# GpSimd scales the halves of the first heads, and attention's scores get a third buffer

## What was changed

The multiply of `own` by the row of gains goes from VectorE, where it stood in step 4, to GpSimd, in step 5 of the same heads. The four banks of scores become six: a third buffer takes the two banks that served only the turned rows at the start and the end of attention and the mixture. The buffer of a step is found by counting on through the heads, (2h + j) mod 3, since eight steps leave two over three. TensorE waits for the exponentials of three steps before, not two. At attention's end the first two turned tiles wait for the last exponentials but one, since they now stand in the third buffer of scores. The making of the queries' parts is as it was.

```diff
@@ -190,6 +190,10 @@
 
     OWN_AT, OWN_HEADS = 4, 6
     assert heads == OWN_AT + OWN_HEADS * FIRST + 4
+
+    def scores_of(h, j, own_step):
+
+        return scores[(2 * (OWN_AT + own_step[1] if own_step else h) + j) % 3]
 
     def over_heads(eng, slot):
 
@@ -358,6 +362,13 @@
             nc.gpsimd.tensor_tensor(pt_lo[2 * parity + half][:, :, keys, :], pt[2 * parity + half][:, :, keys, :],
                                     as_f32(hi[half][q][:]), ALU.subtract).then_inc(s_ptlo, 1)
 
+        def scale_own(t, b):
+            pool.wait_ge(s_own_in, t * 32 + (b * 16 + 16))
+            pool.wait_ge(s_gain_in, t * 32 + (b * 16 + 16))
+            half = own[:, b * BANK:(b + 1) * BANK].rearrange("p (j a c) -> p a j c", j=HALF, c=SB)
+            nc.gpsimd.tensor_tensor(half, half, gain_row[:].rearrange("p (a c j) -> p a j c", j=HALF, c=SB),
+                                    ALU.mult).then_inc(s_scaled, 1)
+
         def add_residual(t, b):
             half = own[:, b * BANK:(b + 1) * BANK]
             pool.wait_ge(s_scaled, t * 2 + (b + 1))
@@ -383,6 +394,8 @@
                     low_queries(1, 1)
                 if j == 7 and not last:
                     low_values(h, parity)
+                if j == 5 and r in (1, 3):
+                    scale_own(t, r // 2)
                 if j == 5 and r in (2, 4):
                     add_residual(t, r // 2 - 1)
                 if j == 1 and r == 5:
@@ -445,11 +458,11 @@
             act.dma_start(v_nat[parity][:], ctx_t[rows_of(h), SPLIT * P:].rearrange("p (b d) -> p b d", d=P)
                          ).then_inc(s_vn_in, 16)
 
-        def exps(s, j, b):
+        def exps(s, j, b, scored):
             act.wait_ge(s_max, s + 1)
             if not (isinstance(s, int) and s < 2):
                 act.wait_ge(s_blocks, s - 1)
-            nc.scalar.activation(probs[j % 2][:], scores[j % 2][:], ACT.Exp, bias=neg_max[:, j:j + 1],
+            nc.scalar.activation(probs[j % 2][:], scored[:], ACT.Exp, bias=neg_max[:, j:j + 1],
                                  accum_out=row_sum[b][:, j:j + 1]).then_inc(s_exp, 1)
 
         def queries(h, b):
@@ -500,7 +513,7 @@
             known = isinstance(h, int)
             more = not (known and h + 2 >= heads)
             for j in range(JB):
-                exps(n + j, j, parity)
+                exps(n + j, j, parity, scores_of(h, j, own_step))
                 if j == 3 and not first:
                     gains(h - 1, 1)
                 if j == 7:
@@ -567,10 +580,10 @@
     def tensor(pe):
         mm = nc.tensor.matmul
 
-        def score_products(s, j, h, b):
-
-            if not (isinstance(s, int) and s < 2):
-                pe.wait_ge(s_exp, s - 1)
+        def score_products(s, j, h, b, scored):
+
+            if not (isinstance(s, int) and s < 3):
+                pe.wait_ge(s_exp, s - 2)
             queries = slice(j * P, (j + 1) * P)
             begins = isinstance(h, int) and h == 0
             for i, (q, k) in enumerate(((q_hi, k_hi), (q_hi, k_lo), (q_lo, k_hi))):
@@ -588,7 +601,7 @@
                 elif j == 0:
                     pe.wait_ge(s_qlo, h + 1)
                 for c in range(2):
-                    last = mm(scores[j % 2][:, c * BANK:(c + 1) * BANK], q[b][:, queries],
+                    last = mm(scored[:, c * BANK:(c + 1) * BANK], q[b][:, queries],
                               k[b][:, c * BANK:(c + 1) * BANK], start=(i == 0), stop=(i == 2))
             last.then_inc(s_scores, 1)
 
@@ -628,6 +641,9 @@
             pe.wait_ge(s_f_in[u // 2], 16)
             if u >= 2:
                 pe.wait_ge(s_lo, u - 1)
+            else:
+
+                pe.wait_ge(s_exp, heads * JB - 1)
             for i in range(4):
                 block = u % 2 * 4 + i
                 ins = pe.transpose(first_turned[u % 2][:, i, :], first_n[u // 2][:, block * P:(block + 1) * P],
@@ -636,7 +652,7 @@
 
         def slot(h, n, parity, first, last, own_step=None):
             for j in range(JB):
-                score_products(n + j, j, h, parity)
+                score_products(n + j, j, h, parity, scores_of(h, j, own_step))
                 attended_products(quarter_in(h, n, j, parity, LAG))
 
         pe.wait_ge(s_const, 4)
@@ -654,9 +670,9 @@
                 turn_first(JB - 1)
 
     def vector(dve):
-        def maxima(s, j):
+        def maxima(s, j, scored):
             dve.wait_ge(s_scores, s + 1)
-            nc.vector.tensor_reduce(neg_max[:, j:j + 1], scores[j % 2][:], AX_X, ALU.max,
+            nc.vector.tensor_reduce(neg_max[:, j:j + 1], scored[:], AX_X, ALU.max,
                                     negate=True).then_inc(s_max, 1)
 
         def blocks(t, j, h):
@@ -687,13 +703,6 @@
                 dve.wait_ge(s_gain, h * 2 + half - 1)
             nc.vector.reciprocal(inv_sum[half][:], row_sum[b][:, half * HALF:(half + 1) * HALF]).then_inc(s_inv, 1)
 
-        def scale_own(t, b):
-            dve.wait_ge(s_own_in, t * 32 + (b * 16 + 16))
-            dve.wait_ge(s_gain_in, t * 32 + (b * 16 + 16))
-            half = own[:, b * BANK:(b + 1) * BANK].rearrange("p (j a c) -> p a j c", j=HALF, c=SB)
-            nc.vector.tensor_tensor(half, half, gain_row[:].rearrange("p (a c j) -> p a j c", j=HALF, c=SB),
-                                    ALU.mult).then_inc(s_scaled, 1)
-
         def own_statistics(t, b):
             dve.wait_ge(s_added, t * 2 + (b + 1))
             nc.vector.bn_stats(own_stats[:, 6 * b:6 * b + 6], own[:, b * BANK:(b + 1) * BANK]).then_inc(s_own_stat, 1)
@@ -726,15 +735,13 @@
             for j in range(JB):
                 if j == 0 and r == 5:
                     dve.wait_ge(s_own_stat, t * 2 + 2)
-                maxima(n + j, j)
+                maxima(n + j, j, scores_of(h, j, own_step))
                 if j == 3 and not last:
                     dve.wait_ge(s_stat, h * 2 + 4)
                 if j == 0 and not first:
                     blocks(n - 1, JB - 1, h - 1)
                 elif j > 0:
                     blocks(n + j - 1, j - 1, h)
-                if j == 4 and r in (1, 3):
-                    scale_own(t, r // 2)
                 if (j, r) in ((4, 4), (7, 4)):
                     own_statistics(t, j // 7)
                 if j == 0 and r == 5:
@@ -1463,12 +1470,11 @@
         shared["s_att"] = [sem(f"s_att{b}") for b in range(2)]
         shared["s_w1_high"] = [sem(f"s_w1_high{k}") for k in range(len(shared["w1_high_loads"]))]
 
-        scores = shared["scores"] = [psum(f"scores{b}", [P, 2 * BANK]) for b in range(2)]
-        spare = [psum(f"spare{b}", [P, 4, P]) for b in range(2)]
+        scores = shared["scores"] = [psum(f"scores{b}", [P, 2 * BANK]) for b in range(3)]
         attended = shared["attended"] = [psum(f"attended{b}", [P, BANK]) for b in range(2)]
         halves = [slice(c * BANK, (c + 1) * BANK) for c in range(2)]
-        shared["turned"] = [tile[:] for tile in spare]
-        shared["spare"] = [tile[:].rearrange("p k n -> p (k n)") for tile in spare]
+        shared["spare"] = [scores[2][:, half] for half in halves]
+        shared["turned"] = [half.rearrange("p (k n) -> p k n", n=P) for half in shared["spare"]]
         shared["work"] = [scores[1][:, half] for half in halves]
         shared["lt_ps"] = scores[0][:, halves[0]]
         shared["y_ps"] = [tile[:] for tile in attended]
```

## What the kernel has to compute

```python
def xattn(q, k, v, gamma):            # q = layernorm(x), k = v = ctx; (4, 1024, 1024)
    B, Dq, Lq = q.shape
    qh = q.reshape(B, 8, Dq // 8, Lq)
    kh = k.reshape(B, 8, Dq // 8, Lk)
    vh = v.reshape(B, 8, Dv // 8, Lk)
    qk = jnp.einsum('bhdq,bhdl->bhql', qh, kh) / jnp.sqrt(Dq // 8)
    ret = jnp.einsum('bhql,bhdl->bhdq', softmax(qk), vh)
    return gamma * ret.reshape(B, Dv, Lq)

def ffn(x, U, V, W1, b1, W2, b2):
    h = relu(einsum('bsd,de->bse', x, W1) + b1)
    alpha = softmax(einsum('bse,ek->bsk', h, W2) + b2)
    uvx = einsum('kdr,bskr->bskd', U, einsum('krd,bsd->bskr', V, x))
    return einsum('bsk,bskd->bsd', alpha, uvx)

x = x + xattn(layernorm(x), ctx, ctx, gamma)
x = x + ffn(layernorm(x), U, V, W1, b1, W2, b2)
```

## The kernel as it stood

| | before |
|---|---|
| median of 3 runs | 1516.05 us (1514.84 to 1519.58) |
| the profiled execution | 1516.91 us, span 1515.1 us |
| granted TensorE clock, mean | 0.999 |
| TensorE busy in the span | 1481.8 us (98%) |
| VectorE busy | 1075.4 us (71%) |
| ScalarE busy | 823.3 us (54%) |
| GpSimd busy | 755.5 us (50%) |
| the DMA engines, mean rate | 224 GB/s |

### Profiler output for the unedited kernel

One profiled execution on the slowest core, in us unless ns is written; L12 is line 12 of the kernel. 1 busy time (PEld: TensorE's weight loads), 2 busy tenths in 40 slices (PEclk: granted clock), 3 DMA queues, 4 the chain that ended last, 5 costly groups with the idle time before them and its releaser, 6 DMA issues.

```text
span 1515.1 us, 20436 instructions
## 1 busy us (share of the span) xinstructions
PE 1481.8 (98%) x6212; PEld 1145.3 (76%) x6212; DVE 1075.4 (71%) x1303; ACT 823.3 (54%) x1264; POOL 755.5 (50%) x472
## 2 busy tenths in 40 slices
PE   6999999999999999999999999999999999999999
PEld 4777776777777677777767877778788887878877
DVE  7999998999999999999757645354464525545212
ACT  6888888889888889898763122111221212112110
POOL 3888997988889789888745201102011020200200
PEclk9999999999999999999999999999999999999999
DMA  6899999899999999999895553735637354463304
GB/s 189 260 273 295 301 283 279 286 281 295 285 282 284 289 294 290 288 288 277 248 371 186 178 208 116 234 120 189 204 115 245 119 203 163 140 221 125 111 1 139
DMA packets 144392, 339.17 MB, mean 224 GB/s; under 512 B 29456, under 2 KB 48912, under 8 KB 144336
## 3 DMA queue, kind: packets, MB, share of 16 engines
q1 hardware_dynamic: 126768, 290.83, 61.5%
q10 hardware_dynamic: 17568, 47.72, 9.1%
HBM read 136.88 MB, written 52.69 MB: 125 GB/s over the span
## 4 chain that ended last, share of the span: by engine, by line
PE 65%; DVE 12%; SPq 8%; issue 6%; DMA 5%; ACT 2%; ACTq 1%; POOL 0%; DVEq 0%; POOLq 0%
PE scores L1140 21%; PE attended L1189 10%; PE scores L591 10%; PE attended L620 7%; SPq L231 7%; PE spare L1171 6%; PE scores L1171 6%; DVE pb L668 5%; DMA pt<-pb 4%; DVE neg_max L659 4%; PE attended L623 3%; PE scores L1155 1%; PE scores L1158 1%; ACT probs L452 1%; ACT pt_hi L431 1%
## 5 line engine op out<-in xcount | busy, mean ns | idle before, releaser
L358 POOL TENSOR_TENSOR pt_lo<-pt,pt_hi 128x512 fp32r<-128x512 f32 x254 | 478.6, 1896 | 102.1 <-ACT pt_hi L431 100.2
L452 ACT ACTIVATE probs<-scores,neg_max 128x1024 f32<-128x1024 f32 x256 | 285.2, 1114 | 88.0 <-DVE neg_max L659 82.8
L668 DVE STREAM_TRANSPOSE pb<-probs 128x1024 f32<-128x1024 f32 x256 | 315.3, 1232 | 18.1 <-DMA pt<-pb 10.9
L659 DVE TENSOR_REDUCE neg_max<-scores 128x1 f32<-128x1024 f32 x256 | 309.0, 1207 | 19.3 <-PE scores L591 18.4
L591 PE MATMUL scores<-k_hi,q_hi 128*128 128x512 f32 x512 | 209.6, 490 | 20.9 <-ACT probs L452 19.7
L431 ACT ACTIVATE pt_hi<-pt 128x512 fp32r<-128x512 f32 (+1 forms) x256 | 214.1, 837 | 7.1 <-DMA pt<-pb 7.0
L1086 ACT ACTIVATE hidden<-scores,b_col 128x512 f32<-128x512 f32 x64 | 44.0, 687 | 314.8 <-PE scores L1140 314.8
L1035 POOL TENSOR_TENSOR rstd<-var_eps,minus_half 128x1 f32<-128x1 f32 x28 | 15.1, 549 | 396.0 <-DVE var_eps L1252 396.0
L1140 PE MATMUL scores<-nt_hi,w_hi 128*128 128x512 f32 x512 | 200.2, 391 | 1.3 <-DVE w_lo L1220 1.3
L1140 PE MATMUL scores<-nt_lo,w_hi 128*128 128x512 f32 x512 | 199.7, 390 | 0.0
L1140 PE MATMUL scores<-nt_hi,w_lo 128*128 128x512 f32 x512 | 199.4, 390 | 0.0
(11 more groups left out here) (114 smaller groups left out, 2609.9 us busy)
## 6 DMA issues: line engine op xcount, KB each, us to landing
pt<-pb SPq DMA_DIRECT2D x512, 256.0 KB, 5.3
attended_rows<-att_out SPq DMA_DIRECT2D x64, 256.0 KB, 5.3
result<-x SPq DMA_DIRECT2D x64, 256.0 KB, 4.2
out<-result SPq DMA_DIRECT2D x64, 256.0 KB, 3.0
k_raw<-in_ctx ACTq DMA_DIRECT2D x30, 512.0 KB, 5.5
x_raw<-in_x ACTq DMA_DIRECT2D x30, 512.0 KB, 6.4
first_n<-attended_rows SPq DMA_DIRECT2D x28, 512.0 KB, 4.3
gain_wide<-gains SPq DMA_DIRECT2D x28, 512.0 KB, 5.3
```

What stands on the lines that cost most here:

```text
L358: nc.gpsimd.tensor_tensor(pt_lo[2 * parity + half][:, :, keys, :], pt[2 * parity + half][:, :, keys, :], as_f32(hi[half][q][:]), ALU.subtr ...
L452: nc.scalar.activation(probs[j % 2][:], scores[j % 2][:], ACT.Exp, bias=neg_max[:, j:j + 1], accum_out=row_sum[b][:, j:j + 1]).then_inc(s_ ...
L659: nc.vector.tensor_reduce(neg_max[:, j:j + 1], scores[j % 2][:], AX_X, ALU.max, negate=True).then_inc(s_max, 1)
L668: nc.vector.transpose(pb[half][:, :, j % HALF, :], probs[j % 2][:]).then_inc(s_blocks, 1)
```

## On the chip

Run time stayed within half a per cent, down by 0.34%.

Over 20 runs of each, the changed kernel takes 1511.3 us (1507.3 to 1518.9) and the kernel before 1517.0 us (1512.2 to 1520.0): a ratio of 0.9966, 95% interval 0.9955 to 0.9977, or 5 us less (5.7 by the medians). The forecast was 17 us less. The profiled execution took 1509.69 us, with a span of 1507.9 us.

What follows compares the result with a forecast made beforehand. VectorE was taken to bound attention: 17.6 us of multiplies plus 17.4 us of score waits gave at best 35.0 us, 1481 us. Half kept gave 1516 - 17 = 1499 us, 8 times in 10 between 1484 and 1513 us.

Steps and rivals of the forecast that it cites:

- The side: Whole kernel: faster by over 0.3% with chance 0.82, within 0.3% 0.11, slower by over 0.3% 0.07.
- the place of the loss: Attention: VectorE's 10.0 us wait for gathers of the probabilities grows as VectorE quickens; DMA engines have 7 or 8% spare.
- The step that failed most: Attention: eight multiplies of 2.19 us leave VectorE, which hardly rests, taking at best 17.6 us off the time.
- The third buffer: Attention: TensorE begins a step's scores one exponential earlier; most of VectorE's 17.4 us wait for scores can go.
- The loss to the transfers: Attention: gathers keep DMA engines 92 and 93% busy, so VectorE's wait grows and not all of 35 us shows.
- the 18 us set aside for all losses together: Attention: the part of the 35.0 us gain not expected to show; half, 17 us, was expected to be kept.
- TensorE's full rows hide waits: Attention: TensorE's 95 and 96 us hold waits; two buffers of scores hold it to VectorE's pace.
- The strongest way to the slower side: Attention: GpSimd's multiply takes 4 us or more, delaying low parts past some 6 us lead; about 1523 us, slower chance 0.07.

## Review

### Why the prediction was wrong

- **The side was right, and the place of the loss was named.** The kernel became faster, VectorE's wait for gathers grew as was said, and GpSimd took the multiplies without becoming the limit. But 1499 us, 17 us less, was forecast, and 5 us came (ratio 0.9966, 0.9955 to 0.9977); the median of 1511.3 us lies at the slow end of the range of 1484 to 1513 us.
- **The step that failed most: that all of VectorE's 17.6 us of multiplies lay on the path**, since VectorE "hardly rests" around them. The two stretches on which that rested, with 92.0 and 94.5 us of work in 96, were the fullest of six; in the other four VectorE worked 88.9 to 90.8 us. The main cause of the small gain is that the time freed turned into waits of VectorE within the next three steps, for the gathers above all. With only the multiplies moved, the time was 1517.1 us against 1517.2 us, ratio 0.9999 (0.9984 to 1.0013). In the same eight heads the stretch from the transpose ahead of the multiply to the maximum behind the low part of the queries went from 9.38 to 9.20 us, 1.4 us in all, though a multiply of 2.19 us had left each: VectorE's wait for gathers in it rose by 1.12 us and its wait for scores by 0.62 us. With the third buffer in place, moving the multiplies gave 1.8 us (1513.1 to 1511.3 us); the stretch gave 2.1 us, and the wait for gathers in it rose by 1.48 us.
- **Without the gathers in the way the multiplies were still not worth 17.6 us.** With gathers of three quarters of the size and fewer products, VectorE waited 0.2 us for gathers, and moving the multiplies gave 3.4 us (1499.1 to 1495.7 us). There the freed time went into a wait for exponentials (0.74 us each), which come late because ScalarE makes the next head's queries just then (1.24 + 1.06 us), and into the low part of the queries, which took 1.83 us in place of 1.19.
- **The third buffer was mis-sized too.** Most of VectorE's 17.4 us of waits for scores was to become time won. 10.0 us of them went with both edits; the third buffer alone gave about 4 us (1513.1 us, ratio 0.9975). Between 40 and 768 us it took 12.6 us of VectorE's waits for scores away, and the wait for gathers rose from 10.0 to 17.4 us.
- **The loss to the transfers was named, but sized too small.** Both edits together raised the wait for gathers by 21.9 us, to 31.9 us, more than the 18 us set aside for all losses together. The transfers hold the changed kernel back: with loads of x and the context cut to an eighth, the changed kernel took 1503.0 us (ratio 0.9910), with the wait at 14.5 us. What waits is the round trip of a buffer: VectorE fills one of two halves, the gather reads it, and only then may it be overwritten. In one head the eight transfers of a half were issued from 309.4 to 317.4 us, and the transpose that overwrites it, ready 3.4 us earlier, began at 323.3 us. With gathers of three quarters of the size that wait was all but gone. For a head's time, though, short loads gave 0.24 us and short gathers 0.33 us, both with fewer products; how much is the round trip and how much the mere amount of transfers stays open. The Trainium skill, Perfetto Trace Analysis, section Optimizing Scalar/DVE Operations, says that moving work off a saturated VectorE may make sense, with the reservation that GpSimd and VectorE share a read port; the trace agrees in part: where the multiplies left, the low part of the queries took 1.24 us in place of 1.19 with nothing else changed and 1.83 us with the short gathers, so the port took back 0.05 to 0.64 us of each 2.19 us, and the waits above took most of the rest.
- **That TensorE's full rows hide waits was right.** Four products fewer in a head, 29 us in all, gave nothing (1513.1 us), with or without short loads (1502.0 against 1503.0 us). The new wait of TensorE for the queries' low part, 8.6 us in the row of its matmuls and 12.6 us in that of its weight loads for much the same stops, is no limit: without it the kernel took 1513.0 us.
- **The strongest way to the slower side did not come about.** That way was a multiply of 4 us or more on GpSimd, which would delay the low parts of the probabilities. GpSimd's multiply took 1.56 us, below the 2 to 4 us estimated.

What stays open is what sets the pace of 22.8 us a head when nothing waits for gathers. VectorE then works 90.6 to 92.5 us of 96 (168 to 648 us) and waits 24 us for exponentials in all (60 to 744 us); ScalarE's place for the queries was not moved in any run. The split of the 8 us of the short loads between a quicker issue (medians 0.92 and 0.85 us a transfer) and a quicker landing (5.4 and 4.8 us) was not tried apart either.

### What to carry to other kernels

The work taken from the fullest engine is not worth its duration if another wait stands ready behind it. A trace can warn of that beforehand: compare the same stretch of the timeline in the iterations that have the operation and in those that do not. Here the trace of the kernel before had both kinds, and their difference gave 5.9 us (9.38 and 8.64 us, eight times) where the row of the operation said 17.6. It was still too much: with the multiplies gone, the same eight heads waited 1.48 us each for the gathers in that stretch, the others 0.22 us, and the eight gave back 1.4 us in all. When the engine works 89 to 94 us of 96 and the transfers are busy over 90% of the time, look first at which wait comes next: here time freed on the engine came back as a wait for the buffer that the transfers still read.

### What the runs showed of the hardware

The low part of the queries on VectorE, a subtraction of two tiles of 128 x 1024, took 1.18 to 1.21 us in the eight heads of the kernel before where a multiply on VectorE ran ahead of it, and 1.55 us on average (1.19 to 1.73) in the other 22. The cause can be read from the times. In a head of the kernel with short gathers, GpSimd subtracted low probabilities from 273.66 to 274.97 us; VectorE's subtraction started at 274.23 and ended at 276.05 us, 1.08 us after GpSimd was done. In a head of the kernel before without a multiply it ended at 260.17 us, again 1.08 us after GpSimd's end at 259.09 us. With a multiply ahead, GpSimd was done at 281.91 us, before VectorE's start at 282.17 us, and the subtraction took 1.20 us. In all 30 heads of the kernel with short gathers the end came 1.07 to 1.09 us after that of the GpSimd operation that had begun first. So VectorE's subtraction waits for GpSimd's operation to end. It goes the other way as well: where GpSimd's next subtraction of low probabilities began during VectorE's, it ended 1.13 to 1.17 us after VectorE's end in both kernels, and took up to 1.64 us in the kernel before in place of 1.30. The Trainium skill, SBUF — State Buffer, section Who interferes with whom, says that a VectorE instruction with two inputs in SBUF contends with a GpSimd instruction that reads SBUF, and the trace agrees with it.

The permuted multiply of 128 x 512 took GpSimd 1.56 us and VectorE 2.19 us, while GpSimd's plain addition of the same size took 1.30 us, 0.26 us less than its permuted multiply. The Trainium skill, GPSIMD Engine Reference, section Engine selection, calls GpSimd about twice as slow as VectorE for elementwise operations with two inputs; for the permuted multiply of this case the measurement is the other way about. For operands in plain order the trace agrees: the one subtraction of the queries of 128 x 1024 that GpSimd makes took it 2.37 us, and VectorE takes 1.19 us for the same shape.
